# A Mamba block with adaptive layer norm on one core: dt and the output gate moved in VectorE's order, layer-norm statistics moved from VectorE to ScalarE, residual and gate transfers moved in SP's order

## The chip, the cores and the metric

One core of a Trainium2 chip runs the whole kernel in one launch. The metric is the device time of a run in microseconds (us). The kernel before took 3810.69 us, the median of three runs (3809.88 to 3810.73).

## The reference: what is computed

The input x has 64 sequences of 128 positions and 512 channels. A condition vector per sequence gives, through silu and one matrix product, a shift, a scale and a gate of 512 values each. The rest, per sequence:

```python
xn = layernorm(x) * g + b                       # mean and variance over 512 channels, eps 1e-5
xn = xn * (1 + scale) + shift
x_in, z = split(xn @ in_proj.T)                 # 1024 channels each
u = silu(causal_conv4(x_in) + conv_b)
dt_r, B, C = split(u @ x_proj.T)                # 64, 16, 16
dt = softplus(dt_r @ dt_proj.T + dt_b)
h_t = h_{t-1} * exp(dt * A) + (dt * u) * B_t    # 16 states for each channel
y = sum_n(h * C) + u * D
out = x + gate * ((y * silu(z)) @ out_proj.T)
```

## The kernel before, in words

**Tiling.** Two sequences make a group g (32 groups, T = 256 positions). The 1024 inner channels are eight blocks of 128, and two blocks make one step m, so a group has four steps (m = 0 to 3) and the run 128 steps that scan. In a step k = 0 and 1 are its two channel blocks. The states of one block are four units n = 0 to 3; a unit holds one state of each partition quarter, 128 x 1024 values.

**One unit.** VectorE writes the input term (dt*u)*B into PSUM (`input_terms`, L763) and scans it with the decay that ScalarE has made (`scan_unit`, L773). GpSimd multiplies the states by C (`weight_states`, L895), TensorE sums them over the states (`sum_states`, L496). The third unit is scanned in two halves (`scan_third`, L786). The last one has its input term from GpSimd (L904) and its decays, which ScalarE writes into PSUM over the input term just read (`last_decays`, L667), so it is scanned after them (`scan_last`, L800). Units share four state buffers: a scan waits until TensorE has summed the unit four before.

**Around the units.** Work for later steps runs between these: TensorE's in-projection, convolution (`convolve`, L430), dt projection two steps ahead, and the out-projection of the group before; ScalarE's softplus in three activations (L641 to L645) and the silus with two table loads a step (L709, L712); VectorE's `make_dt` (L753), which makes dt out of the softplus two steps ahead, `gate_y` (L813), which multiplies y of the step before by silu(z), and `apply_gate` (L822), which multiplies a quarter of the out-projection by the output gate. GpSimd's `make_xdt` (L910) multiplies dt by u; `add_residual` (L926) adds the gated output to x. The convolution and the dt projection share the PSUM bank ps_cvdt, so a convolution waits for `make_dt`; in_proj_z and the out-projection share ps_zo, so both wait for `apply_gate`.

**Layer norm.** For group g+3, in step m = 3 of group g, VectorE takes `statistics` (L734, two instructions of 128x512), `aggregate` (L739) and, after ScalarE's rstd (L576, L578), `negate_mean` (L746). ScalarE's `normalize` (L583) and the copy `keep_for_z` (L604) follow at the start of the next step.

**Order.** Each engine has a hand-written list of items per step; an item with offset k belongs to the step k later. Groups 2 to 27 run in a loop, whose waits compare with register values (104 steps); groups 0, 1 and 28 to 31 are unrolled (24 steps), as are the two groups of steps ahead of the first scan and the two behind the last. All DMAs are issued from SP in one order: spreads of dt and dt*u over the state partitions (`spread`, L326, tile rep), the stores they read from (`store_dtx`, L313), rows of B and C, x for the layer norm, x for the residual (L298), the gate rows (L302) and the results (L307).

VectorE's list of one step, where `stats` is true in step m = 3:

```python
for k in (0, 1):
    input_terms(k, 0); scan_unit(k, 0)
    input_terms(k, 1)
    if k == 0: gate_y of the step before
    if k == 1 and stats: aggregate()
    scan_unit(k, 1); input_terms(k, 2)
    scan_third(k, 0); scan_third(k, 1)
    if k == 0 and stats: statistics(g + 3, 0); statistics(g + 3, 1)
    if k == 1: make_dt two steps ahead; apply_gate(g - 1, m)
    scan_last(k, 0); scan_last(k, 1)
if stats: negate_mean(g + 3)
```

Of the kernel before, what the change touches and what calls it, by code (L numbers as in the profile page):

```python
# [29 lines left out]
P = 128  # L30
# [4 lines left out]
def mamba_block(nc, x, c_t, ln_g, ln_b, ada_wt, ada_b_col, ada_b_gate, in_wt, conv_w, conv_b, xproj_wt, dt_wt,  # L35
# [3 lines left out]
    ALU = mybir.AluOpType  # L39
# [8 lines left out]
    BG = 2  # L48
# [22 lines left out]
    with ctx:  # L71
        def sb(name, shape):
            return ctx.enter_context(nc.sbuf_tensor(name, shape, F32))

        def sem(name):
            return ctx.enter_context(nc.semaphore(name))
# [20 lines left out]
        mod_b = sb("mod_b", [P, KD, B])  # L97

        x_ln = sb("x_ln", [P, BG, D])
        st6 = sb("st6", [P, BG, 6])  # L100
        mv = sb("mv", [P, BG, 2])
        rstd = sb("rstd", [P, BG])
        nmr = sb("nmr", [P, BG])
        xn = sb("xn", [P, KD, T])
# [76 lines left out]
        s_aneg = sem("a_neg_ready")  # L181

        s_xl = sem("x_loaded")
        s_st = sem("stats_taken")
        s_var = sem("var_ready")
        s_lnv = sem("ln_var")
        s_rstd = sem("rstd_ready")
        s_nmr = sem("minus_mean_rstd_ready")
# [54 lines left out]
        def exists(g):  # L243
            return not isinstance(g, int) or 0 <= g < G
# [29 lines left out]
        def _(eng):  # L274
# [81 lines left out]
            def step(g, par, m):  # L356
                if m == 0 and exists(g):
                    load_c(g, par, 2)
                    load_c(g, par, 3)
                if m == 0 and exists(g - 2):  # L360
                    store_out(g - 2, par)
                if m == 0 and exists(g):
                    load_residual(g, par)
                item(g, par, m, 1, spread, 0, 0)
                item(g, par, m, 1, spread, 0, 1)
                if m == 3 and exists(g + 1):
                    load_b(g + 1, 1 - par)
                    load_c(g + 1, 1 - par, 0)
                    load_c(g + 1, 1 - par, 1)
                item(g, par, m, 1, spread, 1, 0)  # L370
                item(g, par, m, 1, spread, 1, 1)
                if m == 1 and exists(g + 3):
                    load_x(g + 3)
                if m == 2 and exists(g + 1):
                    store_c(g + 1, 1 - par)
                item(g, par, m, 2, store_dtx, 1)
                item(g, par, m, 2, store_dtx, 0)
                if m == 3 and exists(g):
                    load_gate(g)

            over_groups(eng, step)
            eng.wait_ge(s_out, 16 * G)
# [187 lines left out]

        @block.scalar
        def _(act):
            def rstd_of(g):
                need(act, s_var, g + 1)
                need(act, s_xhat, BG * g)
                nc.scalar.activation(rstd[:, :], mv[:, :, 1], ACT.Ln, bias=eps_t[:, 0:1]).then_inc(s_lnv, 1)  # L576
                need(act, s_lnv, g + 1)
                nc.scalar.activation(rstd[:, :], rstd[:, :], ACT.Exp, scale=-0.5).then_inc(s_rstd, 1)  # L578

            def normalize(g):  # L580
                need(act, s_nmr, g + 1)
# [95 lines left out]
            act.wait_ge(s_aexp, 1)  # L677
            nc.scalar.activation(a_neg[:, :, :], a_neg[:, :, :], ACT.Copy, scale=-1.0).then_inc(s_aneg, 1)
            act.wait_ge(s_eps, 1)
            rstd_of(0)  # L680
            for e in range(NC):
                for j in range(TAPS):
# [13 lines left out]
            def step(g, par, m):  # L696
# [14 lines left out]
                item(g, par, m, 0, silu_z)  # L711
                nc.scalar.preload_act_table_set("natural_log_exp_and_others")  # L712
                item(g, par, m, 7, conv_input)
                item(g, par, m, 1, decays, 0, 0)
                item(g, par, m, 2, softplus)
                item(g, par, m, 1, decays, 0, 1)
                item(g, par, m, 0, last_decays, 1)
                item(g, par, m, 1, decays, 0, 2)
                if m == 3 and exists(g + 3):
                    rstd_of(g + 3)  # L720
                if m == 0 and exists(g + 2):
# [5 lines left out]
        @block.vector  # L727
        def _(dve):
            v = nc.vector

            def statistics(g, b):
                if b == 0:
                    need(dve, s_xl, 16 * (g + 1))
                v.bn_stats(st6[:, b, :], x_ln[:, b, :]).then_inc(s_st, 1)  # L734

            def aggregate():

                for b in range(BG):
                    last = v.bn_aggr(mv[:, b, :], st6[:, b, :])  # L739
                last.then_inc(s_var, 1)  # L740

            def negate_mean(g):

                need(dve, s_rstd, g + 1)
                need(dve, s_xhat, BG * g)
                v.scalar_tensor_tensor(out=nmr[:, :], in0=mv[:, :, 0], scalar=-1.0, in1=rstd[:, :],  # L746
                                       op0=ALU.mult, op1=ALU.mult).then_inc(s_nmr, 1)

            def make_dt(g, par, m):
                M = NP * g + m  # L750
# [78 lines left out]
            for b in range(BG):  # L829
                statistics(0, b)  # L830
            dve.wait_ge(s_st, BG)
            aggregate()
            dve.wait_ge(s_small, 16 * SMALL)
            v.tensor_scalar(adb[:, KD:2 * KD], adb[:, KD:2 * KD], 1.0, None, ALU.add).then_inc(s_adb1, 1)
            dve.wait_ge(s_var, 1)
            negate_mean(0)
            dve.wait_ge(s_ada_tr, 1)
            dve.wait_ge(s_adb1, 1)
            for k in range(KD):
# [12 lines left out]
            v.tensor_tensor(gate_rows, gate_bias, ps_ada[2][0:B, 0:D], ALU.add).then_inc(s_gate_row, 1)  # L852

            def step(g, par, m):
                stats = m == 3 and exists(g + 3)
                for k in (0, 1):
                    item(g, par, m, 0, input_terms, k, 0)
                    item(g, par, m, 0, scan_unit, k, 0)
                    if k == 1 and stats:
                        need(dve, s_st, BG * (g + 4))  # L860
                        need(dve, s_nmr, g + 3)
# [3 lines left out]
                    if k == 1 and stats:  # L865
                        aggregate()
                    item(g, par, m, 0, scan_unit, k, 1)
                    item(g, par, m, 0, input_terms, k, 2)
                    item(g, par, m, 0, scan_third, k, 0)
                    item(g, par, m, 0, scan_third, k, 1)  # L870
                    if k == 0 and stats:
                        statistics(g + 3, 0)
                        statistics(g + 3, 1)
                    if k == 1:
                        item(g, par, m, 2, make_dt)
                        if exists(g - 1):
                            apply_gate(g - 1, m)
                    item(g, par, m, 0, scan_last, k, 0)
                    item(g, par, m, 0, scan_last, k, 1)
                if stats:  # L880
                    negate_mean(g + 3)

            over_groups(dve, step)

# [117 lines left out]
```

## Time and profile before

| what | value |
|---|---|
| median of the runs | 3810.69 us |
| the profiled execution's own time | 3811.77 us |
| its span, first to last instruction | 3809.9 us |
| VectorE (DVE) busy | 3533.3 us, 93% |
| GpSimd (POOL) busy | 3242.2 us, 85% |
| TensorE (PE) busy | 3126.3 us, 82% |
| ScalarE (ACT) busy | 2766.7 us, 73% |
| DMA | 442.30 MB, mean 116 GB/s |

A busy share is an average over the span. What decides is which engine never waits in the steady part; there an instruction's cost is the distance from its start to the start of the next one on the same engine, not its duration, because neighbours can overlap or leave a gap. An idle time in brackets in a timeline names the instruction whose end released the waiting one.

### The profile page before, as it was taken

To read this page: it belongs to the slowest core of one execution; us is meant where nothing else is said; L and a number is where in the kernel's file an instruction comes from. 1 tells how busy PE (TensorE), PEld (TensorE's weight loads), DVE (VectorE), ACT (ScalarE), POOL (GpSimd) and SP (SyncE) were. 2 spreads that over 40 slices of the span, in tenths; PEclk is the share of its full clock that TensorE was granted. 3 is DMA by queue.
4 is the path that set the end of the run, shared out by engine and by line. 5 is a ranking of instruction groups with operands and counts; after the bars stand their busy time and mean duration, and the time that the engine had idled before them with its cause. 6 is when DMAs were issued, how large, how long until landed. Compare 5 with 4: busy or idle time off the path is not lost.

```text
span 3809.9 us, 60180 instructions
## 1 busy us (share of the span) xinstructions
PE 3126.3 (82%) x18424; PEld 2004.9 (53%) x18424; DVE 3533.3 (93%) x2866; ACT 2766.7 (73%) x5775; POOL 3242.2 (85%) x1668
## 2 busy tenths in 40 slices
PE   7778888888888888888888888888888888888876
PEld 4545555555555555555555555555555555555534
DVE  0699999999999999999999999999999999999997
ACT  5677777777777777777777777777777777767766
POOL 0688888888888888888888888888888888888996
PEclk9899999999999999999999999999999999999977
DMA  4333333333333333333333333333333333233331
GB/s 164 107 113 118 115 110 119 123 119 113 114 116 112 127 120 114 110 117 115 125 115 120 107 115 121 125 113 123 106 113 123 122 115 124 102 116 118 117 118 63
DMA packets 203786, 442.30 MB, mean 116 GB/s; under 512 B 18721, under 2 KB 106017, under 8 KB 203522
## 3 DMA queue, kind: packets, MB, share of 16 engines
q1 hardware_dynamic: 203522, 438.75, 33.3%
q8 instruction: 169, 2.77, 0.3%
q14 instruction: 95, 0.78, 0.1%
HBM read 353.62 MB, written 85.07 MB: 115 GB/s over the span
## 4 chain that ended last, share of the span: by engine, by line
POOL 41%; issue 30%; DVE 16%; PE 6%; DMA 4%; SPq 1%; ACT 1%; POOLq 1%; DVEq 0%; ACTq 0%
POOL h L895 32%; DVE h L773 6%; POOL dbu L904 5%; DVE ps_dbu L763 4%; DMA c_bc<-bc_rows 3%; POOL dtx L910 3%; DVE h L800 3%; DVE h L786 2%; PE ps_cvdt L430 1%; PE ps_zo L510 1%; PE ps_in L416 1%; POOLq L237 1%; POOL x_res L926 1%; PE ps_sum L496 1%; SPq L313 1%
## 5 line engine op out<-in xcount | busy, mean ns | idle before, releaser
L895 POOL TENSOR_TENSOR h<-h,c_bc 128x1024 f32<-128x1024 f32 x1024 | 2411.6, 2359 | 427.5 <-DVE h L786 307.0
L654 ACT ACTIVATE dec<-rep,a_neg 128x256 f32<-128x256 f32 x3072 | 1303.2, 495 | 599.8 <-DVE h L773 582.7
L773 DVE TENSOR_TENSOR_SCAN h<-dec,ps_dbu 128x1024 f32<-128x1024 f32 x512 | 1169.4, 2284 | 38.3
L496 PE MATMUL ps_sum<-h,fold 128*32 128x256 f32 x8192 | 667.4, 398 | 482.6 <-POOL h L895 477.8
L763 DVE TENSOR_TENSOR ps_dbu<-rep,ps_b 128x1024 f32<-128x1024 f32 x768 | 943.7, 1229 | 29.9
L786 DVE TENSOR_TENSOR_SCAN h<-dec,ps_dbu 128x512 f32<-128x512 f32 x512 | 596.9, 1207 | 30.9 <-issue 3.9
L496 PEld LDWEIGHTS ps_sum<-h,fold 128*32 128x32 f32 x8192 | 162.6, 109 | 871.1 <-POOL h L895 763.8
L430 PE MATMUL ps_cvdt<-xs,taps 128*128 128x256 f32 x2048 | 517.3, 395 | 121.7 <-DVE dtx L753 118.2
L904 POOL TENSOR_TENSOR dbu<-rep,b_bc 128x1024 f32<-128x1024 f32 x256 | 605.2, 2364 | 0.0
L667 ACT ACTIVATE ps_dbu<-rep,a_neg 128x256 f32<-128x256 f32 x1024 | 445.8, 468 | 217.4 <-DVE h L786 208.9
L800 DVE TENSOR_TENSOR_SCAN h<-ps_dbu,dbu 128x512 f32<-128x512 f32 x512 | 594.9, 1203 | 1.7 <-ACT ps_dbu L667 1.6
L479 PE MATMUL ps_zo<-xz,w_in 128*128 128x256 f32 x2048 | 535.2, 406 | 42.1 <-issue 42.1
L510 PE MATMUL ps_zo<-w_out,yz 128*128 128x256 f32 x2048 | 517.5, 396 | 2.8 <-DVE gated L822 1.9
L430 PEld LDWEIGHTS ps_cvdt<-xs,taps 128*128 128x128 f32 x2048 | 371.2, 191 | 278.4 <-DVE dtx L753 139.8
L416 PE MATMUL ps_in<-xn,w_in 128*128 128x256 f32 x2048 | 511.0, 393 | 3.9 <-ACT xn L592 3.4
L479 PEld LDWEIGHTS ps_zo<-xz,w_in 128*128 128x128 f32 x2048 | 385.7, 198 | 185.3 <-issue 139.3
L510 PEld LDWEIGHTS ps_zo<-w_out,yz 128*128 128x128 f32 x2048 | 373.9, 192 | 151.3 <-issue 107.6
L416 PEld LDWEIGHTS ps_in<-xn,w_in 128*128 128x128 f32 x2048 | 370.9, 190 | 145.8 <-issue 102.8
L910 POOL TENSOR_TENSOR dtx<-dtx,u 128x512 f32<-128x512 f32 x128 | 163.6, 1278 | 118.2 <-DVE dtx L753 118.2
L709 ACT ACT_TABLE_LOAD x144 | 184.8, 1283 | 2.5
L712 ACT ACT_TABLE_LOAD x144 | 184.8, 1283 | 2.4
L592 ACT ACTIVATE xn<-ps_in,mod_b,mod_a 128x128 f32<-128x128 f32 x256 | 96.3, 456 | 104.3 <-PE ps_in L400 104.3
(77 smaller groups left out, 1921.4 us busy)
## 6 DMA issues: line engine op xcount, KB each, us to landing
rep<-dtx_rows SPq DMA_DIRECT2D x512, 512.0 KB, 4.8
dtx_rows<-dtx SPq DMA_DIRECT2D x512, 128.0 KB
x_ln<-x SPq DMA_DIRECT2D x32, 512.0 KB, 6.5
c_bc<-bc_rows SPq DMA_DIRECT2D x128, 128.0 KB, 5.1
x_res<-x SPq DMA_DIRECT2D x32, 512.0 KB, 3.7
gate<-gate_rows SPq DMA_DIRECT2D x32, 512.0 KB, 6.2
out<-x_res SPq DMA_DIRECT2D x32, 512.0 KB, 4.3
w_in<-in_wt SPq DMA_DIRECT2D x2, 2048.0 KB, 15.5
```

Source lines behind the costliest of these rows:

```text
L416: last = nc.tensor.matmul(ps_in[:, a * T:(a + 1) * T], w_in[:, k, e * P:(e + 1) * P], xn[:, k, :], start=(k == 0), stop=(k == KD - 1))
L430: last = nc.tensor.matmul(ps_cv[:, a * T:(a + 1) * T].rearrange("p (b t) -> p b t", b=BG), taps[:, 2 * m + a, j, :], xs[:, a, :, j:j + S], ...
L479: last = nc.tensor.matmul(ps_z[:, a * T:(a + 1) * T], w_in[:, k, DI + e * P:DI + (e + 1) * P], xz[:, par, k, :], start=(k == 0), stop=(k = ...
L496: last = nc.tensor.matmul(ps_y[j * CB:(j + 1) * CB, a * T:(a + 1) * T], fold[:, :], h[:, i % NH, j, :], start=False, stop=(n == QN - 1))
L510: last = nc.tensor.matmul(ps_zo[:, 0:HD], yz[:, par, c, b * S:(b + 1) * S], w_out[:, c, half * HD:(half + 1) * HD], start=(c == 0), stop=( ...
L654: last = nc.scalar.activation(dec[:, n, j, :], rep[:, k, 0, j, :], ACT.Exp, scale=a_neg[:, 2 * m + k, j, n:n + 1])
L763: v.tensor_tensor(ps_dbu[:, :].rearrange("p (c t) -> p c t", c=NB), rep[:, k, 1, :, :], ps_b[:, n * T:(n + 1) * T][:, None, :].to_broadcas ...
L773: v.tensor_tensor_scan(h[:, n, :, :].rearrange("p c t -> p (c t)"), dec[:, n, :, :].rearrange("p c t -> p (c t)"), ps_dbu[:, :], 0.0, ALU. ...
L786: v.tensor_tensor_scan(h[:, n, js, :].rearrange("p c t -> p (c t)"), dec[:, n, js, :].rearrange("p c t -> p (c t)"), ps_dbu[:, half * 2 * ...
L800: last = v.tensor_tensor_scan(h[:, n, js, :].rearrange("p c t -> p (c t)"), ps_dbu[:, half * 2 * T:(half + 1) * 2 * T], dbu[:, js, :].rear ...
L895: nc.gpsimd.tensor_tensor(hb, hb, c_bc[:, n, :][:, None, :].to_broadcast([P, NB, T]), ALU.mult).then_inc(s_hc, 1)
L904: nc.gpsimd.tensor_tensor(dbu[:, :, :], rep[:, k, 1, :, :], b_bc[:, None, :].to_broadcast([P, NB, T]), ALU.mult).then_inc(s_dbu_last, 1)
```

## The change

VectorE loses `statistics`, `aggregate` and `negate_mean`. ScalarE gets `mean_of` at the end of step m = 2 (two copies of 128x512 that also add up their rows, one small scaling) and, in `rstd_of` at the end of step m = 3, two squares with the same summing and two small products for minus mean times rstd. `make_dt` goes from behind `scan_third` to between the third input term and `scan_third` of k = 1; ScalarE's softplus goes ahead of the next step's first decays, and `last_decays` of k = 1 ahead of the second decays. `apply_gate` goes from the end of a step to between the first input term and its scan in the next step. In SP's order the gate rows are loaded at the start of the next group, the result is stored at the end of step m = 0, and x for the residual is loaded in step m = 2. The SBUF that is set aside as scratch for DMA becomes smaller (1024 bytes a partition).

```diff
@@ SP, step
                 if m == 0 and exists(g):
                     load_c(g, par, 2)
                     load_c(g, par, 3)
-                if m == 0 and exists(g - 2):
-                    store_out(g - 2, par)
-                if m == 0 and exists(g):
+                if m == 0 and exists(g - 1):
+                    load_gate(g - 1)
+                if m == 2 and exists(g):
                     load_residual(g, par)
                 item(g, par, m, 1, spread, 0, 0)
                 item(g, par, m, 1, spread, 0, 1)
...
                 item(g, par, m, 2, store_dtx, 1)
                 item(g, par, m, 2, store_dtx, 0)
-                if m == 3 and exists(g):
-                    load_gate(g)
+                if m == 0 and exists(g - 2):
+                    store_out(g - 2, par)
@@ ScalarE
+            def mean_of(g):
+                need(act, s_xl, 16 * (g + 1))
+                need(act, s_nmr, BG * g)
+                for b in range(BG):
+                    need(act, s_sum, BG * g + b)
+                    nc.scalar.activation(scrap[:, :], x_ln[:, b, :], ACT.Copy,
+                                         accum_out=sums[:, b:b + 1]).then_inc(s_sum, 1)
+                need(act, s_sum, BG * (g + 1))
+                nc.scalar.activation(nmean[:, :], sums[:, :], ACT.Copy, scale=-1.0 / D).then_inc(s_nmean, 1)
+
             def rstd_of(g):
-                need(act, s_var, g + 1)
+                need(act, s_nmean, g + 1)
                 need(act, s_xhat, BG * g)
-                nc.scalar.activation(rstd[:, :], mv[:, :, 1], ACT.Ln, bias=eps_t[:, 0:1]).then_inc(s_lnv, 1)
+                for b in range(BG):
+                    need(act, s_ssq, BG * g + b)
+                    nc.scalar.activation(scrap[:, :], x_ln[:, b, :], ACT.Square, bias=nmean[:, b:b + 1],
+                                         accum_out=ssq[:, b:b + 1]).then_inc(s_ssq, 1)
+                need(act, s_ssq, BG * (g + 1))
+                nc.scalar.activation(rstd[:, :], ssq[:, :], ACT.Ln, scale=1.0 / D, bias=eps_t[:, 0:1]).then_inc(s_lnv, 1)
                 need(act, s_lnv, g + 1)
                 nc.scalar.activation(rstd[:, :], rstd[:, :], ACT.Exp, scale=-0.5).then_inc(s_rstd, 1)
+                need(act, s_rstd, g + 1)
+                for b in range(BG):
+                    nc.scalar.activation(nmr[:, b:b + 1], nmean[:, b:b + 1], ACT.Copy,
+                                         scale=rstd[:, b:b + 1]).then_inc(s_nmr, 1)
...
+            mean_of(0)
             rstd_of(0)
...
                 item(g, par, m, 7, conv_input)
+                item(g, par, m, 2, softplus)
                 item(g, par, m, 1, decays, 0, 0)
-                item(g, par, m, 2, softplus)
+                item(g, par, m, 0, last_decays, 1)
                 item(g, par, m, 1, decays, 0, 1)
-                item(g, par, m, 0, last_decays, 1)
                 item(g, par, m, 1, decays, 0, 2)
+                if m == 2 and exists(g + 3):
+                    mean_of(g + 3)
                 if m == 3 and exists(g + 3):
                     rstd_of(g + 3)
@@ VectorE, step (statistics, aggregate and negate_mean are gone)
-                stats = m == 3 and exists(g + 3)
                 for k in (0, 1):
                     item(g, par, m, 0, input_terms, k, 0)
+                    if k == 0 and m == 0 and exists(g - 2):
+                        apply_gate(g - 2, 3)
+                    if k == 0 and m > 0 and exists(g - 1):
+                        apply_gate(g - 1, m - 1)
                     item(g, par, m, 0, scan_unit, k, 0)
...
                     item(g, par, m, 0, input_terms, k, 2)
+                    if k == 1:
+                        item(g, par, m, 2, make_dt)
                     item(g, par, m, 0, scan_third, k, 0)
                     item(g, par, m, 0, scan_third, k, 1)
...
-                    if k == 1:
-                        item(g, par, m, 2, make_dt)
-                        if exists(g - 1):
-                            apply_gate(g - 1, m)
                     item(g, par, m, 0, scan_last, k, 0)
                     item(g, par, m, 0, scan_last, k, 1)
@@ kernel
-    nc = bacc.Bacc("TRN2", target_bir_lowering=False, num_devices=1)
+    nc = bacc.Bacc("TRN2", target_bir_lowering=False, num_devices=1, dynamic_dma_scratch_size=1024)
```

## Rows read from the trace of the kernel before

**Rows 1.** Busy time of each engine in the loop (start:end, us, busy, clock, DMA)

```profile
352.00:3329.00 2977.00, 2485.21 (x14907) 1602.21 (x14905) 2861.81 (x2310) 2197.18 (x4621) 2630.62 (x1351) 0.99 0.34 117
```

**Rows 2.** VectorE's timeline, steps m = 2 and 3 (start us, us, engine, line)

```profile
2019.45 0.69 DVE L813 TENSOR_TENSOR yz<-ps_sum,sz 128x512 f32<-128x512 f32 x1 [1.12 <-PE ps_sum L496]
...
2037.02 2.33 DVE L786 TENSOR_TENSOR_SCAN h<-dec,ps_dbu 128x512 f32<-128x512 f32 x2
2039.27 0.67 DVE L753 SCALAR_TENSOR_TENSOR dtx<-ps_cvdt,sp 128x512 f32<-128x512 f32 x1
2039.85 0.41 DVE L822 TENSOR_TENSOR gated<-gate,ps_zo 128x256 f32<-128x256 f32 x1
2040.18 2.33 DVE L800 TENSOR_TENSOR_SCAN h<-ps_dbu,dbu 128x512 f32<-128x512 f32 x2
2042.55 1.23 DVE L763 TENSOR_TENSOR ps_dbu<-rep,ps_b 128x1024 f32<-128x1024 f32 x1
2043.90 2.29 DVE L773 TENSOR_TENSOR_SCAN h<-dec,ps_dbu 128x1024 f32<-128x1024 f32 x1
2046.22 1.23 DVE L763 TENSOR_TENSOR ps_dbu<-rep,ps_b 128x1024 f32<-128x1024 f32 x1
2047.36 0.68 DVE L813 TENSOR_TENSOR yz<-ps_sum,sz 128x512 f32<-128x512 f32 x1
2047.96 2.28 DVE L773 TENSOR_TENSOR_SCAN h<-dec,ps_dbu 128x1024 f32<-128x1024 f32 x1
```

**Rows 3.** Who waited for whom, whole run (total us, times, longest us)

```profile
DVE dtx L753 <- ACT sp L645: 47.9, 2, 32.4
DVE yz L813 <- PE ps_sum L496: 40.3, 32, 3.7
...
ACT dec L654 <- DMA rep<-dtx_rows: 15.3, 14, 5.3
```

**Rows 4.** VectorE's timeline, the statistics in step m = 3

```profile
2053.88 1.26 DVE L734 BATCH_NORM_STATS2 st<-x_ln 128x6 f32<-128x512 f32 x2
2055.05 2.32 DVE L800 TENSOR_TENSOR_SCAN h<-ps_dbu,dbu 128x512 f32<-128x512 f32 x2
...
2069.26 2.33 DVE L800 TENSOR_TENSOR_SCAN h<-ps_dbu,dbu 128x512 f32<-128x512 f32 x2
2071.52 0.60 DVE L746 SCALAR_TENSOR_TENSOR nmr<-mv,rstd 128x2 f32<-128x2 f32 x1
2072.05 1.22 DVE L763 TENSOR_TENSOR ps_dbu<-rep,ps_b 128x1024 f32<-128x1024 f32 x1
```

**Rows 5.** Groups by line, shapes apart (count | busy us, mean ns | idle us)

```profile
L583 ACT ACTIVATE x_ln<-x_ln,nmr,rstd 128x512 f32<-128x512 f32 x64 | 48.6, 807 | 27.3 <-DVE nmr L746 23.6 <-DVE mod_b L848 3.8
L604 ACT ACTIVATE xz<-xn 128x1024 f32<-128x1024 f32 x32 | 33.3, 1041 | 0.0
...
L739 DVE BATCH_NORM_AGGREGATE mv<-st 128x2 f32<-128x6 f32 x64 | 7.8, 163 | 0.1
L578 ACT ACTIVATE rstd<-rstd 128x2 f32<-128x2 f32 x32 | 6.5, 203 | 1.0
```

**Rows 6.** VectorE's timeline, an unrolled step

```profile
3672.47 1.23 DVE L763 TENSOR_TENSOR ps_dbu<-rep,ps_b 128x1024 f32<-128x1024 f32 x1
3673.74 2.29 DVE L773 TENSOR_TENSOR_SCAN h<-dec,ps_dbu 128x1024 f32<-128x1024 f32 x1
```

**Rows 7.** TensorE's timeline in steps m = 1 and m = 2

```profile
2010.87 2.00 PE L430 MATMUL ps_cvdt<-xs,taps 128*128 128x256 f32 x8 [1.22 <-DVE dtx L753]
...
2045.59 0.64 PE L496 MATMUL ps_sum<-h,fold 128*32 128x256 f32 x8 [1.11 <-POOL h L895]
```

**Rows 8.** GpSimd's timeline, last unit of step m = 2

```profile
2043.19 2.35 POOL L895 TENSOR_TENSOR h<-h,c_bc 128x1024 f32<-128x1024 f32 x1 [0.16 <-POOL dtx L910]
```

**Rows 9.** ScalarE's timeline: end of softplus, first decays of step m = 3

```profile
2035.90 0.63 ACT L645 ACTIVATE sp<-sp 128x512 f32<-128x512 f32 x1
...
2046.22 1.70 ACT L654 ACTIVATE dec<-rep,a_neg 128x256 f32<-128x256 f32 x4 [4.33 <-DVE h L773]
```

More of the change, by code:

```diff
@@ L99, in mamba_block @@
         x_ln = sb("x_ln", [P, BG, D])
-        st6 = sb("st6", [P, BG, 6])
-        mv = sb("mv", [P, BG, 2])
+        scrap = sb("scrap", [P, D])
+        sums = sb("sums", [P, BG])
+        nmean = sb("nmean", [P, BG])
+        ssq = sb("ssq", [P, BG])
         rstd = sb("rstd", [P, BG])
@@ L183, in mamba_block @@
         s_xl = sem("x_loaded")
-        s_st = sem("stats_taken")
-        s_var = sem("var_ready")
+        s_sum = sem("row_sums")
+        s_nmean = sem("minus_mean_ready")
+        s_ssq = sem("square_sums")
         s_lnv = sem("ln_var")
@@ L572, in _ @@
         def _(act):
+            def mean_of(g):
[7 more added lines that the diff above has]
+                nc.scalar.activation(nmean[:, :], sums[:, :], ACT.Copy, scale=-1.0 / D).then_inc(s_nmean, 1)
             def rstd_of(g):
-                need(act, s_var, g + 1)
+                need(act, s_nmean, g + 1)
                 need(act, s_xhat, BG * g)
-                nc.scalar.activation(rstd[:, :], mv[:, :, 1], ACT.Ln, bias=eps_t[:, 0:1]).then_inc(s_lnv, 1)
+                for b in range(BG):
[4 more added lines that the diff above has]
+                nc.scalar.activation(rstd[:, :], ssq[:, :], ACT.Ln, scale=1.0 / D, bias=eps_t[:, 0:1]).then_inc(s_lnv, 1)
                 need(act, s_lnv, g + 1)
                 nc.scalar.activation(rstd[:, :], rstd[:, :], ACT.Exp, scale=-0.5).then_inc(s_rstd, 1)
+                need(act, s_rstd, g + 1)
+                for b in range(BG):
+                    nc.scalar.activation(nmr[:, b:b + 1], nmean[:, b:b + 1], ACT.Copy,
+                                         scale=rstd[:, b:b + 1]).then_inc(s_nmr, 1)
             def normalize(g):
-                need(act, s_nmr, g + 1)
+                need(act, s_nmr, BG * (g + 1))
                 for b in range(BG):
@@ L729, in _ @@
             v = nc.vector
[L731 to L747, printed above, removed]
             def make_dt(g, par, m):
@@ L828, in _ @@
             v.memset(xdbl[RB:P, :, :], 1.0).then_inc(s_padded, 1)
[L829 to L832, printed above, removed]
             dve.wait_ge(s_small, 16 * SMALL)
             v.tensor_scalar(adb[:, KD:2 * KD], adb[:, KD:2 * KD], 1.0, None, ALU.add).then_inc(s_adb1, 1)
-            dve.wait_ge(s_var, 1)
-            negate_mean(0)
             dve.wait_ge(s_ada_tr, 1)
@@ L854, in step @@
             def step(g, par, m):
-                stats = m == 3 and exists(g + 3)
                 for k in (0, 1):
                     item(g, par, m, 0, input_terms, k, 0)
+                    if k == 0 and m == 0 and exists(g - 2):
+                        apply_gate(g - 2, 3)
+                    if k == 0 and m > 0 and exists(g - 1):
+                        apply_gate(g - 1, m - 1)
                     item(g, par, m, 0, scan_unit, k, 0)
-                    if k == 1 and stats:
-                        need(dve, s_st, BG * (g + 4))
-                        need(dve, s_nmr, g + 3)
                     item(g, par, m, 0, input_terms, k, 1)
@@ L864, in step @@
                         item(g, par, m, -1, gate_y)
-                    if k == 1 and stats:
-                        aggregate()
                     item(g, par, m, 0, scan_unit, k, 1)
                     item(g, par, m, 0, input_terms, k, 2)
+                    if k == 1:
+                        item(g, par, m, 2, make_dt)
                     item(g, par, m, 0, scan_third, k, 0)
                     item(g, par, m, 0, scan_third, k, 1)
-                    if k == 0 and stats:
-                        statistics(g + 3, 0)
-                        statistics(g + 3, 1)
-                    if k == 1:
-                        item(g, par, m, 2, make_dt)
-                        if exists(g - 1):
-                            apply_gate(g - 1, m)
                     item(g, par, m, 0, scan_last, k, 0)
                     item(g, par, m, 0, scan_last, k, 1)
-                if stats:
-                    negate_mean(g + 3)
             over_groups(dve, step)
```

## The prediction

> **What bounds the kernel now.** First I read the busy table of the loop, which is 2977 of the 3809.9 us [rows 1]: VectorE is busy 2861.8 us, 96%, GpSimd 2630.6 (88%), TensorE at a granted clock of 0.99 (the 2.4 GHz level) 2485.2, ScalarE 2197.2 (74%). 26 groups run there, so one group takes 2977 / 26 = 114.5 us. Then the waits [rows 3]: VectorE waits for ScalarE's softplus twice, for 47.9 us in sum, and the longest (32.4) can only be the filling of the pipeline; inside the steady part its one regular wait is `gate_y` for TensorE's sum, 32 times. The timeline shows one of 1.12 [rows 2]. Less the longest (3.7, where the last groups drain) it is 40.3 - 3.7 = 36.6 us in 31 groups, 1.18 each. So VectorE sets the time, and each of its instructions costs its start-to-start distance. The reader should see two distances there [rows 2]. An instruction that needs nothing of the one in front starts before that one has ended: `gate_y` 2047.36 - 2046.22 = 1.14 us behind an input term of 1.23. A scan that needs the input term in front starts 2043.90 - 2042.55 = 1.35 behind it. The gap of 0.21 is dead time, and independent work can stand in it: with `gate_y` between, the scan comes 2047.96 - 2046.22 = 1.74 behind the input term, so `gate_y`, 0.60 from start to start, costs 0.39. In the unrolled steps the distance is 1.27 [rows 6], the gap 0.13.
>
> **Statistics off VectorE.** Two `statistics` instructions take 2055.05 - 2053.88 = 1.17 us; `negate_mean` makes the step boundary 2072.05 - 2069.26 = 2.79 [rows 4] in place of 2042.55 - 2040.18 = 2.37 [rows 2], 0.42. The two aggregations (7.8 us in all [rows 5]) stand in a gap already: bounds 0 and 7.8, taken at 0, since gap and work are both about 0.2. Of 32 groups 29 do this while VectorE scans: 29 x 1.59 = **46.1 us** gained.
>
> **dt and gate into gaps.** Now `make_dt` costs 2039.85 - 2039.27 = 0.58 and `apply_gate` 2040.18 - 2039.85 = 0.33, both between independent instructions [rows 2]. Behind an input term each keeps what exceeds the gap: 0.37 and 0.12. That is 0.42 a step for 104 loop steps, 43.7 us, and 2 x 0.13 for some 22 unrolled ones, 5.7: **49.4 us** gained.
>
> **`gate_y`'s wait.** In the m = 1 step TensorE's convolution waited 1.22 us for `make_dt` [rows 7]; from there on, with the x projection between, it works without a break to the sum that `gate_y` of m = 2 waits for. With dt made ahead of the third scan that 1.22 goes. But VectorE also comes 0.42 earlier, so the wait shrinks from 1.18 to about 1.18 - 1.22 + 0.42 = 0.4: 0.8 x 31 = **24.8 us** gained (bounds: nothing, if TensorE is held elsewhere; 36.6, if the wait goes whole).
>
> **ScalarE's new work.** It waits 4.33 us ahead of the first decays of m = 3 [rows 9]; `mean_of`, two copies under the 0.81 of a `normalize` [rows 5] and a small one, fits there. `rstd_of` is tight. Count from E, the end of the third scan of k = 1 (the start of what follows it, 2039.27 [rows 2]). ScalarE finishes that block's last decays at 2046.22 - 4.33 - 1.70 = 2040.19 [rows 9], E + 0.9. Then two sets of decays (one more than now, since `last_decays` is moved in front of it) at 1.70 or a little less, two squares at 0.81, four small activations at 0.2 to 0.3, two normalizes at 0.81, the copy of 1.04 [rows 5], two more sets: E + 12.9 by full durations, some 0.4 less with their overlaps. VectorE comes to E + 7.3 at `gate_y` (below), then 0.60, 2.32, 1.35 and both halves of the third scan, 2.25 (2039.27 - 2037.02), to E + 13.8, where it wants the first `last_decays`, 0.9 of work: ScalarE must be there by E + 12.9. So only the reading out of the sums, in no row, decides: 0 to 0.81 for each of two (a square over again), taken as a small activation, 0.2 [rows 5], since it moves one value a partition. Cost 0 to 1.4 us in 30 groups (up to 42 us), taken at 0.1: **3 us** lost.
>
> **SP.** `load_gate` now waits for the last `apply_gate`, VectorE's second item of the step; behind it in SP's order stand the spreads for the next step, which wait for `last_decays` of k = 0, later in the same step, so this wait never ends last. The residual load no longer waits for the result's store in front of spreads. Cover: ScalarE lost 15.3 us to spreads in the whole run [rows 3], VectorE none. If the gate's transfer delays a spread, softplus now runs ahead of the decays that need it. Count 0, bounds -4 to +4. The scratch reservation touches no instruction; 0.
>
> **Filling.** The second wait for softplus, 47.9 - 32.4 = 15.5 us [rows 3], shrinks, as softplus no longer stands behind decays that wait for a transfer; ScalarE's longer statistics give some back. Bounds +15 and -5; taken as **2 us** gained.
>
> **Sum:** 46.1 + 49.4 + 24.8 - 3 + 2 = 119.3. The profiled execution took 3811.77, 1.9 over its span, and stands 1.1 above the median; 3811.8 - 119.3 - 1.1 = **3691 us**.
>
> **What is late next.** GpSimd's chain: from E it multiplies unit 6, makes dt*u, and starts unit 7 at 2043.19, E + 3.92 [rows 8]; TensorE's sum begins at 2045.59 and takes 0.64 [rows 7], so `gate_y` can go at about E + 7.0. VectorE, without dt and gate behind the third scan, reaches `gate_y` at 2.37 + (1.14 + 0.33) + 2.32 + 1.14 = E + 7.3. The slack is 0.3 us, in each step.
>
> **A rule that speaks against the change.** The rows show 1.14 us behind an independent neighbour against 1.35 behind a needed one [rows 2]. The Trainium skill, "VectorE: DVE Perf Modes", section "The DRAIN you can't avoid", says that the next Vector operation does not start until the pipe is empty, and that dropping semaphores does not shorten a chain. By that rule the moves of dt and gate would save nothing and the sum would lack the second term; the trace disagrees, with a start 0.09 us ahead of the neighbour's end.
>
> **Rivals.**
> 1. *Every instruction drains, so the gaps cannot be filled.* Against it: the 1.74 with `gate_y` between. Then the 49.4 go, but TensorE's 1.22 are regained whole, so the wait goes (36.6 for 24.8): 119.3 - 49.4 + 11.8 = 81.7, 3729 us. Chance 0.06. It is the rule of the skill just named.
> 2. *ScalarE late in m = 0.* Readouts as long as the squares: 42 us instead of 3, 3730 us. For it: no row prices the readout. Chance 0.13.
> 3. *GpSimd and TensorE bind `gate_y` in every step.* Were the 0.3 of slack 0.3 short, 128 x 0.3 = 38 us: 3729 us. For it: a small slack; against: the chain's pieces are all in rows. Chance 0.09.
> 4. *Slower: dt waits for softplus in every step.* Softplus now ends at 2035.90 + 0.63 = 2036.53 [rows 9], 2.74 ahead of dt. dt moves to 2.25 + 0.58 = 2.83 ahead of E, E itself comes 0.37 later, and softplus a set of decays (1.6) earlier: slack 2.74 - 2.83 + 0.37 + 1.6 = 1.9 us. If softplus cannot move up, because the dt projection in front is not ready, and ScalarE's other work puts it off, each us beyond the slack costs 126 us. The gain is used up at 1.9 + 0.95; at 3.1 us late: 3691 + 1.2 x 126 = 3842 us. Against it: dt never waits in the steady part now. Chance 0.06 for slower, 0.03 that it stops near no change.
> 5. *The change does not do what it says*, as VectorE were held by something that no wait names. At 96% busy there is no room: inside the rest.
>
> **How the numbers follow.** The forecast has 0.63: 3668 to 3706, its ends from the bounds of filling, wait, readout and aggregations. Rivals 1 to 3 end at 3729 to 3730, so 3668 to 3736 takes them in and leaves out the last rivals and the tails, under 2 in 10. A run of this kernel tells about 0.2% (7.6 us) from no change. Faster by more: 0.63 + 0.06 + 0.13 + 0.09 = 0.91; within it 0.03; slower 0.06.
>
> **What would show it.** Right: no BATCH_NORM on VectorE; the scan behind `apply_gate` starts about 1.47 behind the input term, the third scan behind dt 1.72; no TensorE wait for dt; `gate_y`'s waits near 0.4 and only in m = 2; a group of about 110.3 us. Wrong: VectorE idle ahead of L800 for ScalarE's last decays in m = 0 (rival 2), `gate_y` waiting in each step (3), dt waiting for softplus (4), or unchanged distances (1).

## The result, and the profile after

The changed kernel takes 3698.88 us (median of 4 runs, 3696.9 to 3700.35) against 3810.29 before: ratio 0.9707, 95% interval 0.969 to 0.9724. The forecast was 3691, between 3668 and 3706, faster. The profiled execution took 3698.47 us, with a span of 3696.6.

VectorE's timeline of the changed kernel, around the end of one step (start us, us, engine, line):

```profile
1998.50 2.29 DVE L781 TENSOR_TENSOR_SCAN h<-dec,ps_dbu 128x1024 f32<-128x1024 f32 x1
2000.83 1.23 DVE L771 TENSOR_TENSOR ps_dbu<-rep,ps_b 128x1024 f32<-128x1024 f32 x1
2001.96 0.68 DVE L761 SCALAR_TENSOR_TENSOR dtx<-ps_cvdt,sp 128x512 f32<-128x512 f32 x1
2002.56 2.32 DVE L794 TENSOR_TENSOR_SCAN h<-dec,ps_dbu 128x512 f32<-128x512 f32 x2
2004.80 2.31 DVE L808 TENSOR_TENSOR_SCAN h<-ps_dbu,dbu 128x512 f32<-128x512 f32 x2
2007.15 1.23 DVE L771 TENSOR_TENSOR ps_dbu<-rep,ps_b 128x1024 f32<-128x1024 f32 x1
2008.29 0.41 DVE L830 TENSOR_TENSOR gated<-gate,ps_zo 128x256 f32<-128x256 f32 x1
2008.62 2.28 DVE L781 TENSOR_TENSOR_SCAN h<-dec,ps_dbu 128x1024 f32<-128x1024 f32 x1
...
2067.34 0.69 DVE L821 TENSOR_TENSOR yz<-ps_sum,sz 128x512 f32<-128x512 f32 x1 [0.28 <-PE ps_sum L499]
```

The third scan starts 1.73 behind the input term with dt between them, the scan behind the gate 1.47; without filler it is 1.35 [rows 2]. So dt costs 0.38 and the gate 0.12, where they cost 0.58 and 0.33. The wait of `gate_y` in the step m = 2 is 0.28, where 1.12 stood. From the gate of a step m = 0 to that four groups later (566.33 to 1009.22) it is 442.9 us. Two of these groups hold a wait that follows below; an ordinary group takes 110.17, the median of the loop's 26, where the median before was 114.5.

VectorE's waits in the changed kernel (total us, times, longest us); they answer to [rows 3]:

```profile
DVE dtx L761 <- ACT sp L668: 93.3, 13, 66.7
...
DVE yz L821 <- PE ps_sum L499: 15.3, 32, 3.4
DVE h L808 <- ACT ps_dbu L690: 5.0, 2, 3.9
```

`gate_y` waits 25.0 us less. But dt now waits for softplus 13 times: twice while the pipeline fills (66.7 and 11.9), and 11 times 0.95 to 1.6 us, 14.7 in all, each in the first step of a turn of the loop, which is two groups. The chain of one of them, TensorE first (L482 is the in-projection of z, L419 that of x, L467 the dt projection):

```profile
569.23 0.64 PE L499 MATMUL ps_sum<-h,fold 128*32 128x256 f32 x8 [0.62 <-POOL h L888]
573.62 3.77 PE L482 MATMUL ps_zo<-xz,w_in 128*128 128x256 f32 x8 [3.75 <-issue]
...
578.72 1.99 PE L482 MATMUL ps_zo<-xz,w_in 128*128 128x256 f32 x8
...
583.71 1.99 PE L419 MATMUL ps_in<-xn,w_in 128*128 128x256 f32 x8
585.54 1.03 PE L467 MATMUL ps_cvdt<-xdbl,w_dt 128*128 128x256 f32 x4
```

ScalarE and VectorE in the same step:

```profile
585.74 0.60 ACT L633 ACTIVATE xs<-ps_in 128x512 f32<-128x512 f32 x1 [2.55 <-PE ps_in L419]
586.68 0.60 ACT L664 ACTIVATE sp<-ps_cvdt 128x512 f32<-128x512 f32 x1 [0.34 <-PE ps_cvdt L467]
...
587.97 0.63 ACT L668 ACTIVATE sp<-sp 128x512 f32<-128x512 f32 x1
...
588.63 0.69 DVE L761 SCALAR_TENSOR_TENSOR dtx<-ps_cvdt,sp 128x512 f32<-128x512 f32 x1 [1.08 <-ACT sp L668]
```

At the back edge of the loop, where it jumps back to its start, TensorE stands still for 3.75 us, released by nothing that the trace shows; its next eight products take 3.77 us where eight later ones take 1.99. So the in-projection of x is late, ScalarE waits for it 2.55 us, softplus ends at 588.60, and dt starts 0.03 behind that. In the kernel before TensorE stood still in the same way at 12 back edges, but dt came later in its step:

```profile
PE ps_zo L479 <- issue: 42.1, 12, 3.8
```

In the changed kernel each of the 11 waits of dt follows such a pause, of 3.3 to 3.8 us. At the twelfth edge the pause is 1.49 us, and dt does not wait. At five edges the profile puts the pause down to ScalarE's copy xz (L627). But in a group without a back edge in front the same products start at 459.59, and that copy ends at 462.04: they don't need it.

ScalarE's new groups in the changed kernel (count | busy us, mean ns | idle us):

```profile
L592 ACT ACTIVATE scrap<-x_ln,nmean 128x512 f32<-128x512 f32 x64 | 45.7, 715 | 1.1
L581 ACT ACTIVATE scrap<-x_ln 128x512 f32<-128x512 f32 x64 | 39.8, 622 | 1.0
...
L581 ACT ACTIVATION_READ_ACCUMULATOR scrap<-x_ln 128x1 f32 x64 | 12.0, 187 | 0.0
```

Reading out a sum takes 187 ns; 0.2 us was the estimate. The tight step m = 0 shows the first row here; the other two show when softplus ends and dt starts in that step:

```profile
465.47 0.87 ACT L690 ACTIVATE ps_dbu<-rep,a_neg 128x256 f32<-128x256 f32 x2 [0.24 <-DVE h L794]
...
474.82 0.63 ACT L668 ACTIVATE sp<-sp 128x512 f32<-128x512 f32 x1
...
477.30 0.68 DVE L761 SCALAR_TENSOR_TENSOR dtx<-ps_cvdt,sp 128x512 f32<-128x512 f32 x1
```

ScalarE had 0.24 us left when it came to the last decays, and VectorE didn't wait. VectorE's two waits for last decays, 5.0 us above, lie in the filling (1.1) and behind the loop's end (3.9, after ScalarE stood still there for 6.6).

### The profile page after: what moved, and what is told of

The parts are those of the page before. It is cut to its first block, busy times and chain, and to the rows that moved or that the text cites. A ratio compares the mean times of both kernels' runs of the same rounds, so it can differ in the third digit from the quotient of the medians.

```text
span 3696.6 us, 60353 instructions
## 1 busy us (share of the span) xinstructions
PE 3111.3 (84%) x18424; PEld 2016.5 (55%) x18424; DVE 3452.3 (93%) x2706; ACT 2865.2 (78%) x6127; POOL 3239.0 (88%) x1668
## 4 chain that ended last, share of the span: by engine, by line
POOL 54%; issue 26%; DVE 12%; PE 4%; ACT 2%; POOLq 1%; DMA 1%; SPq 0%; DVEq 0%; ACTq 0%
POOL h L888 38%; POOL dbu L897 9%; DVE h L781 5%; POOL dtx L903 4%; DVE ps_dbu L771 2%; DVE h L794 2%; POOL x_res L919 2%; DVE h L808 2%; PE ps_cvdt L433 1%; ACT dec L677 1%; POOLq L240 1%; PE ps_zo L513 1%; PE ps_in L419 1%; PE ps_sum L499 1%; PE ps_in L446 0%
## 5 line engine op out<-in xcount | busy, mean ns | idle before, releaser
L677 ACT ACTIVATE dec<-rep,a_neg 128x256 f32<-128x256 f32 x3072 | 1282.8, 495 | 249.4 <-DVE h L781 247.9
L794 DVE TENSOR_TENSOR_SCAN h<-dec,ps_dbu 128x512 f32<-128x512 f32 x512 | 595.4, 1204 | 14.7 <-issue 1.1
L482 PE MATMUL ps_zo<-xz,w_in 128*128 128x256 f32 x2048 | 535.8, 407 | 40.8 <-issue 23.9
L419 PE MATMUL ps_in<-xn,w_in 128*128 128x256 f32 x2048 | 510.9, 393 | 3.9 <-ACT xn L615 3.4
L482 PEld LDWEIGHTS ps_zo<-xz,w_in 128*128 128x128 f32 x2048 | 386.1, 199 | 186.5 <-issue 140.5
L419 PEld LDWEIGHTS ps_in<-xn,w_in 128*128 128x128 f32 x2048 | 370.8, 190 | 145.7 <-issue 102.7
L761 DVE SCALAR_TENSOR_TENSOR dtx<-ps_cvdt,sp 128x512 f32<-128x512 f32 x128 | 87.4, 683 | 93.3 <-ACT sp L668 93.3
```

Source lines behind the costliest of these rows:

```text
L419: last = nc.tensor.matmul(ps_in[:, a * T:(a + 1) * T], w_in[:, k, e * P:(e + 1) * P], xn[:, k, :], start=(k == 0), stop=(k == KD - 1))
L482: last = nc.tensor.matmul(ps_z[:, a * T:(a + 1) * T], w_in[:, k, DI + e * P:DI + (e + 1) * P], xz[:, par, k, :], start=(k == 0), stop=(k = ...
L677: last = nc.scalar.activation(dec[:, n, j, :], rep[:, k, 0, j, :], ACT.Exp, scale=a_neg[:, 2 * m + k, j, n:n + 1])
L794: v.tensor_tensor_scan(h[:, n, js, :].rearrange("p c t -> p (c t)"), dec[:, n, js, :].rearrange("p c t -> p (c t)"), ps_dbu[:, half * 2 * ...
```

## Experiments

All are timed against the kernel before on the same chip; "after" is the changed kernel, 3698.88 us, 0.9707. Ratios have intervals of about 0.0013 to either side, some 5 us. Waits are read from the one profiled execution of each kernel, so they are best added up against the spans.

**The statistics alone.** The kernel before, with `mean_of` and `rstd_of` of the change, the rest as it was:

```
-                    if k == 0 and stats:
-                        statistics(g + 3, 0)
-                        statistics(g + 3, 1)
...
+                if m == 2 and exists(g + 3):
+                    mean_of(g + 3)
...
```

> The kernel before with the layer-norm statistics on ScalarE and nothing else changed. If VectorE's start-to-start distances price it, 29 groups lose 1.17 + 0.42 us: 46 us less than before, about 3764 us, and gate_y still waits about 1.2 us in each m = 2 step. If ScalarE's longer work comes late for the last decays in m = 0, VectorE waits there once a group and less than half of the 46 us is left, above 3787 us.

Measured: 3768.72 us, 0.9896 (0.9881 to 0.9911). The medians differ by 41.7 us, the profiled spans by 45.1 (3809.9 - 3764.8). The ratio's interval is 34 to 45 us, so the term of 46.1 lies just beyond its end. By the traces it holds: the loop's 26 groups are 42.8 us shorter, where 26 x 1.59 is 41.3.

**The moves alone.** All moves of dt, gate, ScalarE's order and SP's, with the statistics on VectorE and `rstd_of` right behind the last decays:

```
                 item(g, par, m, 0, last_decays, 1)
+                if m == 3 and exists(g + 3):
+                    rstd_of(g + 3)
                 item(g, par, m, 1, decays, 0, 1)
```

> The kernel before with dt, the output gate, ScalarE's softplus order and SP's order as in the changed kernel, the statistics left on VectorE (rstd placed right behind the last decays of k = 1, so that minus mean times rstd is not late). If the gaps behind input terms can be filled: 49.4 + 24.8 us of gain, less some 15 us of waits for softplus at the loop's boundary, near 3750 us. If every instruction drains and gaps cannot be filled: only TensorE's wait goes, 36.6 us at best, 3774 us or more.

Measured: 3725.31, 0.9777 (0.9763 to 0.979), some 25 us better than expected. VectorE's timeline of this run shows part of it:

```profile
2020.48 2.31 DVE L800 TENSOR_TENSOR_SCAN h<-ps_dbu,dbu 128x512 f32<-128x512 f32 x2
2022.71 0.30 DVE L746 SCALAR_TENSOR_TENSOR nmr<-mv,rstd 128x2 f32<-128x2 f32 x1
2022.94 1.22 DVE L763 TENSOR_TENSOR ps_dbu<-rep,ps_b 128x1024 f32<-128x1024 f32 x1
```

`negate_mean` takes 0.30 where it took 0.60 [rows 4], and the step's boundary is 2022.94 - 2020.48 = 2.46, 0.12 above one without it, not 0.42. Here rstd had been ready for 0.8 us; before, it ended 0.13 ahead of `negate_mean`. So 0.3 of the 0.42, some 9 us in 29 groups, goes away with an earlier rstd, without taking the statistics off VectorE. Another 4 are the waits of dt at the edges, 11.0 us where 15 were expected. The rest of the 25 is not accounted for.

**The same with rstd late**, at the end of ScalarE's step as before has it:

```
-                if m == 3 and exists(g + 3):
-                    rstd_of(g + 3)
                 item(g, par, m, 1, decays, 0, 1)
                 item(g, par, m, 1, decays, 0, 2)
+                if m == 3 and exists(g + 3):
+                    rstd_of(g + 3)
```

> As b_moves_only (the moves with the statistics on VectorE), but with rstd left at the end of ScalarE's step m=3, where before has it, and not right behind last_decays. With the new order of ScalarE's step, VectorE comes to negate_mean some 2.3 us ahead of rstd's end, as worked out from the rows of b_moves_only: 29 groups by 2.3 is 67 us, about 3792. If VectorE doesn't wait there, 3725 as b_moves_only. The first would say that in this order the statistics on VectorE are tied to ScalarE's step, and that moving them to ScalarE takes away a wait besides their own time.

Measured: 3824.09, 1.0034 (1.0022 to 1.0046): slower than before by 0.3%, and 32 us worse than expected. VectorE's group of `negate_mean` in this run, and one of them:

```profile
L746 DVE SCALAR_TENSOR_TENSOR nmr<-mv,rstd 128x2 f32<-128x2 f32 x32 | 46.1, 1442 | 96.3 <-ACT rstd L578 96.3
...
2079.11 1.52 DVE L746 SCALAR_TENSOR_TENSOR nmr<-mv,rstd 128x2 f32<-128x2 f32 x1 [2.45 <-ACT rstd L578]
```

In the run before this one it had 10.1 us of work and 23.6 of waits. The waits (96.3 - 23.6 = 72.7) are the expected mechanism; another 36.0 are in the instruction's own duration, 1.44 on average (46.1 in all, 10.1 in the run before). Against that dt waits 10.9 less: 97.8 in all, and the medians differ by 98.8, the spans by 93.9. So the moves and the statistics are no independent gains: with the new order of ScalarE, the statistics in their old place eat up all that the moves bring.

**Gate back**, between the third and the last scan:

```
-                    if k == 0 and m == 0 and exists(g - 2):
-                        apply_gate(g - 2, 3)
...
+                    if k == 1 and exists(g - 1):
+                        apply_gate(g - 1, m)
                     item(g, par, m, 0, scan_last, k, 0)
```

> The changed kernel with the output gate back behind the third scan of k = 1. If a gap is what it saves: 0.21 us in 104 loop steps and 0.13 in 24, so 25 us more than the changed kernel, near 3724 us; gate_y no longer waits in m = 2, which gives up to 8 us back. If the gap saves nothing: as the changed kernel, 3699 us.

Measured: 3717.56, 0.9753 (0.974 to 0.9766), 18.7 us above after. The waits that changed:

```profile
DVE dtx L761 <- ACT sp L668: 86.9, 10, 67.0
DVE gated L830 <- PE ps_zo L513: 24.3, 16, 6.6
...
DVE yz L821 <- PE ps_sum L499: 8.1, 5, 3.7
```

VectorE comes later to `gate_y`, which waits 7.2 us less, and to dt, 6.4 less; the gate itself waits 7.0 more for TensorE (17.3 in after). With the 25 expected for the gaps that makes 18 of the 18.7.

**dt back**, between the third and the last scan:

```
-                    if k == 1:
-                        item(g, par, m, 2, make_dt)
                     item(g, par, m, 0, scan_third, k, 0)
                     item(g, par, m, 0, scan_third, k, 1)
+                    if k == 1:
+                        item(g, par, m, 2, make_dt)
```

> The changed kernel with dt back behind the third scan of k = 1, ScalarE's order unchanged. If the early dt gives both the gap and TensorE's wait: 25 us for the gap, 1.2 - 0.3 = 0.8 to 1.0 us in 31 groups for gate_y's wait (25 to 30 us), less about 15 us since dt then comes too late to wait for softplus: near 3736 us, with gate_y waiting about 1.2 us in m = 2 and TensorE's convolution waiting for dt again. If the gain of gate_y's wait came from elsewhere (the gate, SP's order), gate_y's wait stays at 0.3 us and the time is near 3709 us.

Measured: 3738.49, 0.9811 (0.9798 to 0.9824), 39.6 above after. The waits in this run:

```profile
DVE dtx L761 <- ACT sp L668: 78.5, 2, 66.6
DVE yz L821 <- PE ps_sum L499: 46.7, 33, 3.4
...
PE ps_cvdt L433 <- DVE dtx L761: 108.0, 111, 2.8
```

TensorE's convolution waits for dt again (4.7 us in after), and with it `gate_y`: 31.4 us more. The 11 waits of dt are gone, 14.7 less. The gap's part is the rest: 39.6 - 31.4 + 14.7 = 23, beside 126 x 0.21 = 26 expected.

**dt one place earlier, between a scan and the third input term**, where both neighbours are independent of it:

```
+                    if k == 1:
+                        item(g, par, m, 2, make_dt)
                     item(g, par, m, 0, input_terms, k, 2)
-                    if k == 1:
-                        item(g, par, m, 2, make_dt)
```

> The changed kernel with dt directly ahead of the third input term of k = 1 instead of directly behind it, so that it stands between independent instructions. If a gap is what dt saves: 0.58 instead of 0.37 us a step, 24 us, and dt, 1.1 us earlier, waits that much longer for softplus at each of 13 loop edges, 15 us: near 3738 us, with 1.35 us again from the third input term to the third scan. If gaps cannot be filled: only the 15 us, 3714 us.

Measured: 3710.81, 0.9729 (0.9716 to 0.9742), 12 us above after. The theory that no gap can be filled had 3714, so its number is near, but the timeline doesn't show its mechanism:

```profile
2004.28 2.29 DVE L781 TENSOR_TENSOR_SCAN h<-dec,ps_dbu 128x1024 f32<-128x1024 f32 x1
2006.49 0.67 DVE L761 SCALAR_TENSOR_TENSOR dtx<-ps_cvdt,sp 128x512 f32<-128x512 f32 x1
2007.07 1.22 DVE L771 TENSOR_TENSOR ps_dbu<-rep,ps_b 128x1024 f32<-128x1024 f32 x1
2008.41 2.33 DVE L794 TENSOR_TENSOR_SCAN h<-dec,ps_dbu 128x512 f32<-128x512 f32 x2
```

The scan stands 1.34 behind the input term again and dt takes 0.58, both as the theory of filled gaps has it. But dt starts 2.21 behind the scan in front of it, where an input term starts 2.33 behind one (above, 1998.50 to 2000.83). There was a smaller gap there too, 0.12, which dt fills: it costs 2.21 + 0.58 - 2.33 = 0.46 here and 0.38 in its place, 0.08 x 126 = 10 us. The rest is dt's waits, 101.2 us in place of 93.3, less 2.7 that `gate_y` waits shorter: 15 in all, where the spans differ by 13.8. The expectation of 38 us had taken the place behind a scan to have no gap.

**ScalarE's order of before** (softplus behind a set of decays, last decays behind two):

```
+                item(g, par, m, 1, decays, 0, 0)
                 item(g, par, m, 2, softplus)
-                item(g, par, m, 1, decays, 0, 0)
-                item(g, par, m, 0, last_decays, 1)
                 item(g, par, m, 1, decays, 0, 1)
+                item(g, par, m, 0, last_decays, 1)
```

> The changed kernel with ScalarE's order of before: softplus behind the first decays, the last decays behind the second. Softplus ends 1.85 us ahead of dt in an ordinary step of the changed kernel; 1.6 us later it would still be in time there, and the wait of 1.4 us at each of 13 loop edges would grow by 1.6: 20 us more, near 3720 us. If dt hangs on softplus in every step (rival 4), each step loses up to 1.6 us: above 3800 us.

Measured: 3701.59, 0.9708 (0.9694 to 0.9721): no difference beyond the interval. The waits of dt are 103.3 us, 10 more, and 14 in number: no ordinary step waits. Half of the 10 lies in the filling; at the edges the waits grow from 14.7 to 19.9, where 20 us more were expected. So this order matters little, and rival 4 falls for the ordinary step.

**The squares once more**: the two squares are done twice, the first pair without reading out its sums, so ScalarE has some 1.4 us more in the tight step:

```
                 for b in range(BG):
+                    need(act, s_dup, BG * g + b)
+                    nc.scalar.activation(scrap[:, :], x_ln[:, b, :], ACT.Square,
+                                         bias=nmean[:, b:b + 1]).then_inc(s_dup, 1)
...
```

> The changed kernel with the two squares of each group's statistics done once more by ScalarE (results thrown away). If ScalarE is as tight in m = 0 as counted (0.24 us left ahead of its last decays), 1.5 us more of work delays VectorE there by about 1.25 us in 29 groups: 36 us more, near 3735 us. If it has room, as the changed kernel: 3699 us.

Measured: 3715.76, 0.9747 (0.9733 to 0.976), 16 above after. VectorE's waits in this run:

```profile
DVE dtx L767 <- ACT sp L674: 82.1, 3, 69.5
DVE h L814 <- ACT ps_dbu L696: 32.6, 30, 2.6
```

VectorE does wait 30 times, about 1 us each, so the slack was as small as it looked. But of the 11 waits of dt at the back edges one is left, of 0.68: the late step is the same m = 0, and a VectorE held up there comes later to dt. Of 32.6 us about half is given back.

**SP's order of before:**

```
-                if m == 0 and exists(g - 1):
-                    load_gate(g - 1)
-                if m == 2 and exists(g):
+                if m == 0 and exists(g - 2):
+                    store_out(g - 2, par)
+                if m == 0 and exists(g):
                     load_residual(g, par)
...
-                if m == 0 and exists(g - 2):
-                    store_out(g - 2, par)
+                if m == 3 and exists(g):
+                    load_gate(g)
```

> The changed kernel with SP's order of before (the store of the output ahead of the spreads, the residual's load in step m=0, the gate's load at the end of step m=3). Theory (the moves of SP's transfers are hidden): no difference, 3699 within 4 us, and the same waits on VectorE. Rival (the transfers ahead of the spreads delay them, and with them the decays): above 3705, with VectorE waiting for last_decays or ps_dbu in steps m=0. A gain would say that the new order costs something.

Measured: 3697.47, 0.9697 (0.9684 to 0.9711): no difference, as the prediction counted.

**No loop**, every step written out, on after and on before:

```
-            for g in (-2, -1, 0, 1):
...
-            with nc.Fori(1, G // 2 - 2, engines=[eng.engine], hint_back_edge=True) as i:
...
+            for g in range(-2, G + 2):
+                for m in range(NP):
+                    step(g, g % 2, m)
```

> The changed kernel with all steps written out, no loop. If the loop's back edge is what makes dt wait (TensorE sits 3.75 us there for no releaser, its products, dt projection and softplus come late): the 14.7 us of dt's waits and about 5 us at the loop's exit go, and some 0.1 us a step by constant waits: 3670 to 3680 us, dt waiting only while the pipeline fills. If something else makes dt late every second group: as the changed kernel. If straight code has to be fetched all along, TensorE or VectorE would stall on it and the time would be above 3699 us.

> The kernel before with its loop written out. In the changed kernel this was worth 25 us, of which 14.7 were waits of dt at the loop's back edges, 5 the loop's exit, and the rest shorter gaps. Theory (in before the late TensorE of the back edge was hidden, as dt came 2.8 us later in the step): only the exit's 4 us and the gaps are to be had; a step of before has five input-to-scan gaps that shrink by 0.09 and two boundaries behind scan_last that grow by 0.09, 0.27 us a step, 28 us in 104 steps: about 3778. Rival (the back edge cost before as much as it costs the changed kernel): 15 us more, about 3763. If the gaps don't shrink as in the trace's unrolled groups: above 3795.

Measured: after without the loop 3673.83, 0.9638 (0.9625 to 0.9651), **the best of all kernels here**; before without it 3782.69, 0.9926 (0.9912 to 0.9939), near the 3778 of the theory that the late TensorE was hidden there. VectorE's waits in after without the loop:

```profile
DVE dtx L754 <- ACT sp L661: 75.8, 2, 63.9
...
DVE yz L814 <- PE ps_sum L492: 13.9, 32, 3.4
```

Only the two waits of the filling are left. The two spans differ by 26.1: the 14.7 of dt, two waits of VectorE behind the loop's exit (3.9 and 1.1), a first scan 2.3 earlier, and 26 ordinary groups by 0.16 (110.17 to 110.01), 4.2, make 26.2. In before the loop costs its exit, 3.9, and the gaps alone (114.51 to 113.52 for an ordinary group): dt waits nowhere but in the filling there, though TensorE stood still at the edges as well.

**A loop of four groups** in six turns, in place of thirteen turns of two:

```
-            with nc.Fori(1, G // 2 - 2, engines=[eng.engine], hint_back_edge=True) as i:
-                for half in (0, 1):
+            with nc.Fori(0, (G - 8) // 4, engines=[eng.engine], hint_back_edge=True) as i:
+                for j in (0, 1, 2, 3):
...
```

> The changed kernel with a loop of six turns of four groups in place of thirteen of two (two groups ahead of it as before, six behind it). Theory (the waits of dt lie at the back edges, where TensorE stands still): seven edges fewer, 7 of 13 parts of 14.7 us, about 8 us off, and two groups more written out: 3690. Rival (the waits come with every second group, whatever the loop): 3699, with as many waits of dt as in the changed kernel.

Measured: 3680.98, 0.9659 (0.9646 to 0.9673), 18 us below after, where half of the edges were expected to bring 8. From TensorE's waits in this run:

```profile
PE ps_sum L499 <- POOL h L888: 542.5, 609, 3.4
PE ps_zo L524 <- DMA h<-ada_wt: 10.4, 1, 10.4
...
PE ps_zo L482 <- issue: 1.6, 5, 0.3
```

The changed kernel has these two in place of the last, one wait for each of its 12 back edges:

```profile
PE ps_zo L482 <- issue: 23.9, 7, 3.8
PE ps_zo L482 <- ACT xz L627: 16.9, 5, 3.4
```

In the loop of four TensorE stands still for about 0.3 us at each of the five edges, and dt waits 75.8 us, twice, as in the straight code. So the wait goes with TensorE's pause, as the theory has it, but the long pause does not come with every back edge. What the pause is, and why a body twice as long has hardly any, is open; no other length was tried.

## Why the prediction was right

- **Statistics, 46.1:** held by the traces, 45.1 by the spans when changed alone; the medians give 41.7. On top of the moves they bring 26.4 by the medians (3725.3 to 3698.9) and 31.8 by the spans (3728.4 to 3696.6). With 9 that the earlier rstd had taken, and 4 that go to longer waits of dt at the edges (53.8 - 32.4 - 10.4 = 11.0 us there with the statistics on VectorE, 14.7 without), the spans make 45.
- **dt and gate into gaps, 49.4:** held. Distances of 1.73 and 1.47 were forecast as 1.72 and 1.47; undone one at a time, they cost 39.6 and 18.7, waits included. Rival 1 falls: had every instruction drained, the two would still cost 0.58 and 0.33. The prediction took this rule from the Trainium skill ("VectorE: DVE Perf Modes", "The DRAIN you can't avoid") and read it too strongly: that section also says "A next op that is not held starts earlier", so it does not claim the drain for every instruction. The rows agree with that sentence: dt starts 1.13 us behind an input term that takes 1.23 (2000.83 to 2001.96).
- **`gate_y`, 24.8:** held, 40.3 to 15.3, and less the longest 36.6 to 11.9; that TensorE's wait for dt was the cause is shown by putting dt back. That it agrees within 0.2 is luck: the 1.18 a group held a wait of 3.2 in the filling. In the loop 1.12 became 0.28, 21.7 us in 26 groups.
- **ScalarE, 3 lost:** nothing lost; the readout is 0.187, and 0.24 us were left in the ordinary m = 0. Rival 2 falls, though the doubled squares show that it would have come at little more.
- **What is late next:** rival 3 falls, `gate_y` waits 0.28 in the loop, in m = 2 alone. **SP, 0** and **filling, 2** (the first scan starts 2.1 earlier) held.
- **The step that missed** is rival 4: it was weighed for every step or none. Its slack was right in the ordinary step (1.9 forecast; softplus ends at 475.45, dt starts at 477.30), but not in the first step behind a back edge, where TensorE's pause was in the trace of before and cost nothing there. The prediction put nothing in its sum for it; it is 14.7 us, with 1.1 at the loop's exit.

Against the profiled execution the sum gave 3692.5; it was 3698.5, 6 more. The loop's 26 groups took 2980.6 us before (351.9 to 3332.5, from input term to input term) and 2880.2 after (344.9 to 3225.1), 100.4 less, where the terms of the loop give 26 x (1.59 + 1.68 + 0.80 - 0.10) = 103.2. So the 14.7 of dt are nearly made up by 11.9 that no term held: 3 us are the lateness of ScalarE that did not come, 3.3 are other waits of VectorE in the loop of before that are gone (1.7 for the out-projection, 1.6 for last decays), and the rest is not accounted for. That the total came out so near is in part luck. Another 3.2 are missing outside the loop, 1.1 of them at its exit; the other 2 are not accounted for.

## What to carry to other kernels

Cost an instruction by start-to-start distances with both its neighbours: a gap behind a needed result, and a smaller one behind a scan, are places for independent work. When work is moved ahead, work out its slack in the worst step, not in the ordinary one: the first step behind a loop's back edge is one of its own, and a pause there that costs nothing today can be the next wait. Try a longer loop body or straight code before tuning further.

## What the runs showed of the hardware

**TensorE's clock behind a pause.** Busy times by stretch around a back edge of the changed kernel (start:end, us; PE, PEld, DVE, ACT, POOL busy; granted clock; DMA share, GB/s):

```profile
560.00:569.80 9.80, 8.58 (x52) 5.04 (x51) 9.73 (x10) 7.47 (x20) 7.86 (x6) 1.00 0.41 144
569.80:573.60 3.80, 0.07 (x4) 0.00 (x0) 3.77 (x4) 3.68 (x7) 3.80 (x2) 0.69 0.44 132
573.60:577.40 3.80, 3.78 (x9) 3.04 (x10) 3.68 (x4) 3.51 (x9) 3.80 (x4) 0.50 0.61 201
577.40:581.00 3.60, 3.60 (x26) 1.88 (x25) 3.44 (x4) 3.57 (x8) 3.60 (x2) 0.91 0.55 187
```

TensorE was busy 0.07 of 3.80 us, and the clock fell: in the next 3.80 us it is 0.50, the level of 1.2 GHz, though TensorE is busy throughout, and that is the stretch of the eight slow products; then it comes back. So a pause of 3.75 us costs 1.78 more behind it (3.77 - 1.99). All 11 long pauses are followed by eight products at 0.50 that take 3.77 or 3.78. TensorE makes up part of the sum in later waits: here its dt projection ends 3.8 us later in its group than in the one before (586.57 - 565.19 against 472.63 - 455.04), and softplus 3.0, more than its slack of 1.9.

**Small operands.** `negate_mean`, on 2 values a partition, took 0.30, 0.60 and 1.52 us in the three kernels above. In the last it started 0.13 behind rstd's end, as it did in before; so the age of its operand alone does not explain it, and the cause is open.
